# A graph layer of 4096 nodes: bound of the scale from row sums on ScalarE, degree sums on GpSimd, three masks inside the prologue

### What does this kernel compute?

```python
def _layernorm(x, axis=-1, eps=1e-05):
    m = jnp.mean(x, axis=axis, keepdims=True)
    v = jnp.var(x, axis=axis, keepdims=True)
    return (x - m) / jnp.sqrt(v + eps)
...
def reference(x, adj, L0_gnn_W, L0_gnn_b):        # x [4096, 256], adj [4096, 4096], W [256, 256], b [256]
    ...
        A = (adj != 0).astype(input_features.dtype)
        hidden = input_features @ W + b
        deg = jnp.sum(A, axis=0)
        return A @ hidden / deg[:, None]
    x = _layernorm(x + _L0_gnn_ref(x, adj, L0_gnn_W, L0_gnn_b), axis=-1)
    return x
```

### Which lines change?

The bound uses, in place of the largest |x| times 256, the largest sum of |x| over a partition's four rows of a group; ScalarE makes these sums (`sum_x`) between its copies, and VectorE's eight reductions go. `x` comes in five chunks, all issued at the start. The scale's steps stand two pairs earlier, masks 0, 1 and 2 are made and turned after pairs 8, 11 and 14, and ScalarE issues its first four quarters' loads after pairs 0 to 3. The degree sums go to GpSimd, as 1024 words of 32 bits in place of 2048 of 16 on VectorE, in one program with the adds of the halves: halves of slab t, then count of slab t + 8. `turn_mask` now also waits for the count that frees its buffer. In the tail ScalarE copies aggregates 26 and 27 after roots 1 and 3 in place of 0 and 1.

```diff
--- before.py
+++ after.py
@@ -25,11 +25,13 @@
 STAGE = 4
 RING = 8
 BANKS = 4
-X_CHUNKS = (1, 3, 4)
-TURN, SPREAD, SPLIT = 7, 8, 9
-
-MASK_AT, TURN_AT = 7, 8
-LOAD_AT = (1, 3, 5, 7)
+X_CHUNKS = (1, 1, 2, 2, 2)
+TURN, SPREAD, SPLIT = 5, 6, 7
+
+SUM_AT = (0, 0, 1, 2, 3, 3, 4, 4)
+LOAD_AT = (0, 1, 2, 3)
+MASK_AT = {8: 0, 11: 1, 14: 2}
+COPY_AT = (1, 3)
 EPS = 1e-5
 WARM_UP = 8
 
@@ -53,6 +55,11 @@
 
     split_after, k = [[] for _ in range(PAIRS + 1)], 0
     for u in range(SPLIT, PAIRS):
+        if u in MASK_AT:
+            if k <= u - 1:
+                split_after[u].append(k)
+                k += 1
+            continue
         while k <= u - 1 and len(split_after[u]) < 2:
             split_after[u].append(k)
             k += 1
@@ -83,6 +90,7 @@
         adj_f = sb("adj_f", [P, STAGE, QUADS, QC], F32)
         mask8 = sb("mask8", [P, QUADS, QC], U8)
         maskT = sb("maskT", [P, RING, GROUPS, P], U32)
+        x_abs = sb("x_abs", [P, WORD * F], F16)
         hilo = sb("hilo", [P, 2, 2 * F], F32)
         deg_acc = sb("deg_acc", [P, GROUPS, P], U32)
         stats = sb("stats", [P, WORD, 6], F32)
@@ -94,7 +102,7 @@
         newton = sb("newton", [P, 2, WORD], F32)
         deg4 = sb("deg4", [P, T], F32)
         inv_deg = sb("inv_deg", [P, T], F32)
-        x_max = sb("x_max", [P, GROUPS], F32)
+        x_sum = sb("x_sum", [P, GROUPS], F32)
         col = sb("col", [P, 12], F32)
 
         early = maskT[:, RING - 2:RING].rearrange("p r m n -> p (r m n)").bitcast(F32)
@@ -114,13 +122,13 @@
         ident_zero, ident_ready = sem("ident_zero"), sem("ident_ready")
         zeros_ready = sem("zeros_ready")
         xT_ready, xT_copied = sem("xT_ready"), sem("xT_copied")
-        h_ready, h_biased, x_maxed = sem("h_ready"), sem("h_biased"), sem("x_maxed")
+        h_ready, h_biased, x_summed = sem("h_ready"), sem("h_biased"), sem("x_summed")
         max_step, max_turned, max_spread = sem("max_step"), sem("max_turned"), sem("max_spread")
         scale_ready = sem("scale_ready")
         hi_ready, lo_ready = sem("hi_ready"), sem("lo_ready")
         mask_made, maskT_ready, deg_added = sem("mask_made"), sem("maskT_ready"), sem("deg_added")
         agg_full, agg_copied, g_ready = sem("agg_full"), sem("agg_copied"), sem("g_ready")
-        deg_step = sem("deg_step")
+        deg_step, deg_zero = sem("deg_step"), sem("deg_zero")
         hi_added = sem("hi_added")
         y_ready, stats_ready, mv_ready = sem("y_ready"), sem("stats_ready"), sem("mv_ready")
         std_ready, newton_step, shift_ready = sem("std_ready"), sem("newton_step"), sem("shift_ready")
@@ -181,19 +189,48 @@
             nc.gpsimd.affine_select(out=ident, in_=ident, compare_op=ALU.not_equal, fill=1.0, base=0,
                                     pattern=[[-1, P]], channel_multiplier=1).then_inc(ident_ready, 1)
 
-            with pool.Fori(0, (T - WORD) // 2) as i:
-                for j in range(2):
-                    pool.wait_ge(agg_copied, 2 * i + (j + 1))
-                    nc.gpsimd.tensor_tensor(g_sb[:, bass.ds(2 * i + j, 1), :], hilo[:, j:j + 1, 0:F], hilo[:, j:j + 1, F:2 * F],
-                                            ALU.add).then_inc(g_ready, 1)
+            nc.gpsimd.memset(deg_acc[:], 0).then_inc(deg_zero, 1)
+            pool.wait_ge(deg_zero, 1)
+
+            def count_edges(t, r):
+
+                pool.wait_ge(maskT_ready, t + 1)
+                nc.gpsimd.tensor_tensor(deg_acc[:], deg_acc[:], maskT[:, r], ALU.add).then_inc(deg_added, 1)
+
+            def add_halves(t, j):
+
+                pool.wait_ge(agg_copied, t + 1)
+                nc.gpsimd.tensor_tensor(g_sb[:, bass.ds(t, 1), :], hilo[:, j:j + 1, 0:F], hilo[:, j:j + 1, F:2 * F],
+                                        ALU.add).then_inc(g_ready, 1)
+
+            count_edges(0, 0)
+            for t in range(1, RING):
+                pool.wait_ge(deg_added, t)
+                count_edges(t, t)
+            with pool.Fori(0, T // RING - 1) as i:
+                for r in range(RING):
+                    add_halves(RING * i + r, r % 2)
+                    pool.wait_ge(deg_added, RING * i + (r + RING))
+                    count_edges(RING * i + (r + RING), r)
+            for t in range(T - RING, T - WORD):
+                add_halves(t, t % 2)
 
         @block.scalar
         def _(act):
             load_x(act, 0, (2, 3))
             act.dma_start(b_sb, b.rearrange("(a f) -> a f", a=1).broadcast_to([P, F])).then_inc(w_landed, 16)
-            load_x(act, 1, (2, 3))
+            for c in range(1, len(X_CHUNKS)):
+                load_x(act, c, (2, 3))
             act.wait_ge(zeros_ready, 1)
             nc.scalar.copy(warm, eps)
+
+            def sum_x(m):
+
+                act.wait_ge(x_landed[x_chunk_of(m)], 16 * QUADS)
+                if m > 0:
+                    act.wait_ge(x_summed, m)
+                nc.scalar.activation(x_abs[:].rearrange("p (t f) -> p t f", t=WORD), x_sb[:, WORD * m:WORD * (m + 1), :],
+                                     ACT.Abs, accum_out=x_sum[:, m:m + 1]).then_inc(x_summed, 1)
 
             def split_hi(u):
 
@@ -207,15 +244,16 @@
                 if u >= 2:
                     act.wait_ge(h_ready, u - 1)
                 nc.scalar.copy(xT_sb[:, u % 2], xT_ps[:, u % 2]).then_inc(xT_copied, 1)
-                if u + 2 < len(X_CHUNKS):
-                    load_x(act, u + 2, (2, 3))
                 if u in LOAD_AT:
                     load_adj(act, 0, LOAD_AT.index(u), (2, 3))
-                if u == SPLIT + 1:
+                for m in range(GROUPS):
+                    if SUM_AT[m] == u:
+                        sum_x(m)
+                if u == SPLIT:
                     act.wait_ge(scale_ready, 1)
-                for k in split_after[max(u - 1, 0)]:
+                for k in split_after[u]:
                     split_hi(k)
-            for k in split_after[PAIRS - 1] + split_after[PAIRS]:
+            for k in split_after[PAIRS]:
                 split_hi(k)
             for t in range(STAGE, PRELOAD):
                 act.wait_ge(mask_made, t - STAGE + 1)
@@ -262,8 +300,8 @@
                 root(m)
                 if m >= 1:
                     normalise(m - 1)
-                if m + 2 < len(copies):
-                    copy_aggregate(copies[m + 2], copies[m + 2] % BANKS)
+                if m in COPY_AT:
+                    copy_aggregate(copies[2 + COPY_AT.index(m)], copies[2 + COPY_AT.index(m)] % BANKS)
             normalise(GROUPS - 2)
 
             root(GROUPS - 1, slice(0, WORD - 1))
@@ -276,7 +314,6 @@
         def _(dve):
             nc.vector.memset(eps, EPS).then_inc(zeros_ready, 1)
             nc.vector.memset(ones, 1.0).then_inc(zeros_ready, 1)
-            nc.vector.memset(deg_acc[:], 0).then_inc(zeros_ready, 1)
             dve.wait_ge(w_landed, 32)
 
             def mask_bytes(t, r, turn, first):
@@ -293,24 +330,14 @@
                 dve.wait_ge(mask_made, t + 1)
                 if not first:
                     dve.wait_ge(agg_full, t - (RING - 1))
+                    dve.wait_ge(deg_added, t - (RING - 1))
                 nc.vector.transpose(
                     maskT[:, r].rearrange("p m (g a) -> p g m a", g=QUADS),
                     mask8[:].bitcast(U32).rearrange("p g (m a) -> p g m a", m=GROUPS)).then_inc(maskT_ready, 1)
 
-            def count_edges(t, r, first):
-
-                dve.wait_ge(maskT_ready, t + 1)
-                if first and r == 0:
-                    dve.wait_ge(zeros_ready, 3)
-                else:
-                    dve.wait_ge(deg_added, t)
-                nc.vector.tensor_tensor(deg_acc[:].bitcast(U16), deg_acc[:].bitcast(U16),
-                                        maskT[:, r].bitcast(U16), ALU.add).then_inc(deg_added, 1)
-
             def mask_slab(t, r, turn, first):
                 mask_bytes(t, r, turn, first)
                 turn_mask(t, r, first)
-                count_edges(t, r, first)
 
             def hidden_pair(u):
 
@@ -319,12 +346,6 @@
                                         b_sb.rearrange("p (k f) -> p k f", k=1).broadcast_to([P, 2, F]),
                                         ALU.add).then_inc(h_biased, 1)
 
-            def max_x(m):
-
-                dve.wait_ge(x_landed[x_chunk_of(m)], 16 * QUADS)
-                nc.vector.tensor_reduce(x_max[:, m:m + 1], x_sb[:, WORD * m:WORD * (m + 1), :], AX.XY, ALU.max,
-                                        apply_absolute_value=True).then_inc(x_maxed, 1)
-
             def split_lo(u):
 
                 dve.wait_ge(hi_ready, u + 1)
@@ -335,14 +356,11 @@
             nc.vector.tensor_reduce(part_max[:, 1:2], w_sb, AX.XY, ALU.max,
                                     apply_absolute_value=True).then_inc(max_step, 1)
             nc.vector.tensor_reduce(b_max, b_sb, AX.X, ALU.max, apply_absolute_value=True).then_inc(max_step, 1)
-            max_x(0)
             for u in range(PAIRS):
                 hidden_pair(u)
-                if u < GROUPS - 1:
```

(21 more changed lines are left out.)

### What did one profiled run look like?

One profiled execution on the slowest core, in us unless ns is written; L12 is line 12 of the kernel. 1 busy time (PEld: TensorE's weight loads), 2 busy tenths in 40 slices (PEclk: granted clock), 3 DMA queues, 4 the chain that ended last, 5 costly groups with the idle time before them and its releaser, 6 DMA issues.

```text
span 289.1 us, 3957 instructions
## 1 busy us (share of the span) xinstructions
PE 262.5 (91%) x1236; PEld 135.5 (47%) x1236; DVE 230.2 (80%) x298; ACT 56.8 (20%) x103; POOL 33.9 (12%) x34
## 2 busy tenths in 40 slices
PE   6499999999999999999999999999999999999100
PEld 6388886444444444444444444444444444444000
DVE  1558999999999877777677777777776789999884
ACT  2123396001010000000011000000000200164662
POOL 0000000003113110111332221111112100010000
PEclk9899999999999999999999999999999999999855
DMA  6999995999999999999999999999999940024455
GB/s 179 322 345 350 343 321 120 225 270 309 313 322 324 319 323 321 326 321 322 320 322 321 316 319 316 318 319 317 316 316 318 319 125 0 1 73 109 108 146 145
DMA packets 21802, 76.03 MB, mean 263 GB/s; under 512 B 2848, under 2 KB 3360, under 8 KB 21792
## 3 DMA queue, kind: packets, MB, share of 16 engines
q1 hardware_dynamic: 11728, 40.05, 46.4%
q10 hardware_dynamic: 10064, 35.85, 40.5%
HBM read 71.70 MB, written 4.19 MB: 262 GB/s over the span
## 4 chain that ended last, share of the span: by engine, by line
PE 66%; DVE 14%; DMA 11%; issue 5%; ACTq 1%; DVEq 1%; ACT 0%
PE agg L543 55%; PE h_ps L509 9%; DMA adj_f<-in_adj_dram 8%; DMA x_sb<-in_x_dram 4%; PE xT_ps L498 2%; DVE g_sb L415 2%; DVE stats L403 2%; DVE mask L288 2%; DVE deg L390 2%; DVE parts L331 1%; DVE mv L407 1%; DVE maskT L296 1%; DVE g_sb L427 1%; DVE newton L442 1%; DVE rstd L445 1%
## 5 line engine op out<-in xcount | busy, mean ns | idle before, releaser
L543 PE MATMUL agg<-parts,maskT 128*128 128x512 f16 x1024 | 221.4, 379 | 0.2 <-DVE maskT L296 0.2
L543 PEld LDWEIGHTS agg<-parts,maskT 128*128 128x128 fp8e5 x1024 | 100.1, 98 | 121.2 <-DVE maskT L296 0.7
L288 DVE TENSOR_SCALAR mask<-adj_f 128x4096 uint8<-128x4096 f32 x32 | 76.7, 2397 | 34.4 <-DMA adj_f<-in_adj_dram 34.4
L187 POOL TENSOR_TENSOR g_sb<-hilo 128x256 f32 x28 | 33.2, 1184 | 223.3 <-ACT hilo L228 147.6
L296 DVE STREAM_TRANSPOSE maskT<-mask 128x1024 uint32<-128x1024 uint32 x32 | 39.9, 1245 | 3.0
L307 DVE TENSOR_TENSOR deg_acc<-deg_acc,maskT 128x2048 uint16<-128x2048 uint16 x32 | 39.8, 1245 | 1.1
L228 ACT COPY hilo<-agg 128x512 f32<-128x512 f32 x24 | 14.0, 584 | 133.9 <-PE agg L543 124.2
L509 PE MATMUL h_ps<-maskT 128*128 128x256 f32 x128 | 31.2, 389 | 0.3 <-ACT maskT L209 0.3
L509 PEld LDWEIGHTS h_ps<-maskT 128*128 128x128 f32 x128 | 24.0, 197 | 3.3 <-DMA maskT<-in_L_gnn_b_dram 0.5
L234 ACT ACTIVATE g_sb<-g_sb,shift,rstd 128x256 f32<-128x256 f32 x31 | 16.0, 588 | 4.8 <-DVE shift L453 4.8
L318 DVE TENSOR_TENSOR g_sb<-h_ps,maskT 128x512 f32<-128x512 f32 x16 | 11.0, 685 | 4.6 <-PE h_ps L509 4.5
(11 more groups left out here) (40 smaller groups left out, 31.8 us busy)
## 6 DMA issues: line engine op xcount, KB each, us to landing
adj_f<-in_adj_dram SPq DMA_DIRECT2D x64, 512.0 KB, 19.8
adj_f<-in_adj_dram ACTq DMA_DIRECT2D x64, 512.0 KB, 18.6
out_dram<-g_sb SPq DMA_DIRECT2D x28, 128.0 KB, 2.0
x_sb<-in_x_dram SPq DMA_DIRECT2D x2, 512.0 KB, 12.2
x_sb<-in_x_dram ACTq DMA_DIRECT2D x2, 512.0 KB, 11.6
x_sb<-in_x_dram ACTq DMA_DIRECT2D x2, 384.0 KB, 8.9
x_sb<-in_x_dram SPq DMA_DIRECT2D x2, 384.0 KB, 8.9
out_dram<-g_sb SPq DMA_DIRECT2D x4, 96.0 KB, 1.9
```

Of the source, the lines that this page charges most:

```text
L187: nc.gpsimd.tensor_tensor(g_sb[:, bass.ds(2 * i + j, 1), :], hilo[:, j:j + 1, 0:F], hilo[:, j:j + 1, F:2 * F], ALU.add).then_inc(g_ready, 1)
L288: nc.vector.tensor_scalar(mask8[:], adj_f[:, r % STAGE], 0.0, float(MARK), ALU.not_equal, ALU.mult).then_inc(mask_made, 1)
L543: last = nc.tensor.matmul(agg[:, r % BANKS, :], words[:, k % WORD::WORD], parts[:, k, :], start=(k == 0), stop=(k == T - 1))
```

### What were the times without the change?

| | us |
|---|---|
| time, median of 3 runs | 295.3 (286.45 to 296.1) |
| profiled execution, span | 289.1 |
| TensorE busy | 262.5 (91%) |
| VectorE busy | 230.2 (80%) |
| ScalarE busy | 56.8 (20%) |
| GpSimd busy | 33.9 (12%) |
| chain that ended last | TensorE 66%, VectorE 14%, DMA 11% |

### Did it help?

The changed kernel takes 314.0 us (309.2 to 319.2, 4 runs), against 291.0 us (286.5 to 296.1) before in the same comparison; the ratio is 1.086 (95% interval 1.071 to 1.101). It is slower by about 23 us. Each kernel also has executions some per cent slower than its fastest; times are medians over all executions, while ratios and their intervals compare the faster ones alone, and so the two can differ by a per cent.

The account below looks back on a forecast made before the run. The end was taken as the adjacency stream's end plus 52 us of tail, TensorE having 14 us of slack. About 9 us gained in the stream less 1.4 lost on the last sum gave about -7.5 us: 287 us, range 280 to 293.

Parts of the forecast that it names:

- The last sum on the path: Tail, last degree sum on GpSimd: costs 2.6 instead of 1.2 us, so 1.4 us lost.
- first step: Prologue: three masks there let SyncE reload three buffers earlier and fill most of the stream's gap, gaining 8.5 to 9 us.
- The hole: Adjacency stream slowed while four landing buffers are full and only one mask is made before the prologue ends: 9.3 us missing.
- The term: Prologue: the gain of 8.5 to 9 us from three masks and SyncE's earlier reload of three buffers.
- VectorE finds room, since it loses the eight reductions: Prologue: VectorE can take the masks because the reductions of |x| leave it; no size of its own.
- Second step: Degree sums on GpSimd: one slab costs it 5.6 us including 2.3 blocked by masks, under the stream's 6.5.
- The rival I named: GpSimd add costs over 3.8 us; at 4.5 us, degree reduce near 265, time about 318 us; slower overall 0.13.

Follow-up runs that it names:

- both edits: Changed kernel with ScalarE's halves of slabs 4 to 6 issued inside the prologue and its load of slab t+8 ahead of its copy: 295.1 us, ratio 1.024.
- the first edit: Changed kernel with ScalarE issuing its halves of slabs 4 to 6 inside the prologue, as masks 0 to 2 free the buffers: 306.3 us, ratio 1.063.

### Why was the prediction wrong?

Forecast was 287 us (280 to 293), faster; measured 314, slower by 8.6%. The main cause of the slowdown is where ScalarE's loads of the adjacency stand in its program. The change puts them behind new waits, twice, and half of every slab is carried by them. With the loads of slabs 4 to 6 moved into the prologue and the later ones ahead of ScalarE's copies, and nothing else altered, the changed kernel took 295.1 us against a control of 311.9: 16.8 of the 21 us between that control (the changed kernel timed again on the same chip) and the kernel before (291.0) are gone. By the ratios to the kernel before, 1.079 and 1.024, it is seven tenths of the loss. Each half of the change lost by itself: with the degree sums put back on VectorE and the new prologue kept, the kernel took 305.5 us, and with the degree sums alone moved to GpSimd 302.6, against 290.8 before.

**What was right.** The end is set by the landing of the last slab and VectorE's tail, not by TensorE: after the change TensorE stood idle for 10.4 us in the tail and finished before VectorE asked for it. The tail kept its length (47.5 and 48.0 us from the degree reduce). A degree sum on GpSimd took 2.35 us (forecast 2.3 to 2.9). The last sum on the path cost 2.46 in place of 1.22 us (forecast 1.4 us lost); not forecast was that the last mask before it took 3.60 in place of 2.29.

**Where it failed, first step.** "Three masks in the prologue let SyncE reload three buffers earlier and fill most of it", 8.5 to 9 us. SyncE carries half of a slab; the other half is ScalarE's, issued behind its last split of the hidden rows. That split waits for VectorE, which had its prologue done at 62.9 instead of 50.9 us, with two masks more in it. So ScalarE's first half went out at 59.2 instead of 48.4 us and its second at 60.0 instead of 53.2, while SyncE itself was earlier for two slabs only, by 6.3 and 1.8 us. The hole grew from 9.3 to 15.0 us, and mask 9 started at 103.7 instead of 92.8; the hole's growth is 5.7 of these 10.9 us, and of the rest some 4 us, by an estimate, are 1.3 MB that SyncE's queue had carried more than before, at 320 GB/s: its halves had landed ahead of ScalarE's, of no use without them. With ScalarE's halves issued inside the prologue, mask 9 comes at 91.8 instead of 104.5 us and the time goes from 311.9 to 306.3; with one mask in the prologue mask 9 starts at 97.4 and the time is 307.1; with the degree sums back on VectorE and this prologue kept, mask 9 is at 105.6. The term was given the wrong sign because only the queue that profits was looked at.

Even in its best form the term is small: with both edits mask 9 starts at 91.1 us, 1.7 us earlier than before.

"VectorE finds room, since it loses the eight reductions" failed with it. The room is at the wrong time: VectorE is busy for 6.4 us between 10 and 30 us where it was busy for 12.7, but from 40 to 60 us it is full in both kernels, and there the masks were put.

**Second step.** GpSimd was priced by its own load, 5.6 us a slab under a stream of 6.5, and that budget holds with room: a sum took 2.35 us and an add of halves 0.80 on average, so masks blocked it far less than the 2.3 us a slab put down for that. Not followed was who waits for it. In its new program all eight first counts come before the first add of halves; ScalarE's third copy of an aggregate out of PSUM waits for that add; and the load behind the copy, of its half of slab 10, went out 12 us after its buffer was free. In the changed kernel this hides behind the first delay: mask 10 came 6.6 us behind mask 9, and from 80 us on the two queues moved about as much as each other. With the first removed it shows: mask 10 came 11.9 us behind mask 9 in place of 6.5. Taking the loads out from behind the copies was then worth 11.2 us (306.3 to 295.1). The loads ahead of the copies without the first edit gave 312.3 us (301.7 to 319.8), no shown gain. The delays cover each other, so their prices don't add: 5.6 for one, none shown for the other, 16.8 for both.

The rival I named, a GpSimd add of over 3.8 us, was priced at 318 us for an add of 4.5, near the measured time, but it wasn't the cause: the add took 2.35 us.

**GpSimd's traffic as the main cause** finds no support. With all 32 sums on GpSimd, the loop ran from 104 to 235 us at 314 GB/s with both edits and at 323 with the loads ahead of the copies alone, against 317 before; with equally large adds on scratch data put into the kernel before, the rate was 291 GB/s ahead of them and 292 with them. A loss of a few us is not ruled out: with these scratch adds the kernel took 296.2 us, a ratio of 1.022 (0.982 to 1.062). GpSimd and VectorE do hold each other up: two splits on VectorE took 3.23 us with a sum beside them and 1.40 without.

```profile
37.95 2.36 POOL L198 TENSOR_TENSOR deg_acc<-deg_acc,maskT 128x1024 uint32<-128x1024 uint32 x1 [35.57 <-DVE maskT L334]
...
38.29 3.23 DVE L352 SCALAR_TENSOR_TENSOR parts<-g_sb,col,parts 128x512 f16<-128x512 f32 x2
...
42.04 1.40 DVE L352 SCALAR_TENSOR_TENSOR parts<-g_sb,col,parts 128x512 f16<-128x512 f32 x2
```

The Trainium skill (GPSIMD Engine Reference, Specifications) says that GpSimd shares its SBUF interfaces with VectorE and contends with instructions there that have two SBUF inputs; a split has two, and this row agrees. It didn't decide the prologue: without sums on GpSimd mask 3 started at 63.3 us, as late as with them (62.9).

**What stays open.** After both edits 4 us remain by the medians (295.1 against 291.0) and 7 by the ratio of 1.024 (1.011 to 1.037); 1.2 of them are the last sum, the rest isn't separated. And the loop's pace between masks differed among executions, 6.4 to 7.1 us, also where GpSimd had no sums (6.93). In the changed kernel's profiled execution 22 slabs took 152.2 us against 143.9, but from 150 to 235 us both queues were at work all along, each with 51 to 52% of the engines' time, and moved 295 GB/s against 314. That looks like the execution's own pace and not like late issues; it isn't shown.

### What carries over to other kernels?

When a transfer is split over two engines' queues, follow both issuers: a slab lands with its later half, so freeing a buffer earlier helps only if both can issue then. When work is moved to an idle engine, look past its load at the order of its program, and at every load that stands in program order behind something that waits for it. An engine's freed time counts only in the stretch where the new work is put. When two delays overlap, removing one shows little or nothing, so try both together.

### What did the runs show of the hardware?

One of the two issuing queues by itself, with packets of 4 KB, moved 207 GB/s while it filled all of the sixteen engines' time (65 to 69 us of the changed kernel); two together moved 323 with each at 51%. So a full busy share is no full rate. The Trainium skill (DMA: Bandwidth & Descriptors, Rules for kernel authors) says that spreading transfers over issuing engines doesn't help bandwidth, since all run on the same sixteen engines; here the second queue gave half as much again, and the measurement decides. The single queue also wrote only its own half of the partitions; whether the queue or the partitions make the difference, no run here separates.

The rate with both queues at work also differed between executions of nearly the same program: 344 GB/s at 30 to 42 us in the kernel before, and 291 in the same kernel with adds on scratch data for GpSimd, ahead of the first of them. The early rate doesn't foretell the later one: in the changed kernel with ScalarE's loads ahead of its copies it was 306 there and 323 from 104 to 235 us, in the changed kernel timed again 343 and 308. The cause is not known.
